# Scan kernel on eight cores: the last layers' TensorE work moved from behind the GRU cell's products to right behind the oscillator's

## The chip, the cores and the metric

One Trainium2 chip, eight cores, each with its own two of the sixteen batch rows; no core waits for another. The time is device microseconds of the slowest core, as the median of several executions. Five engines of a core run their own instruction streams in order and meet at semaphores: TensorE (PE), VectorE (DVE), ScalarE (ACT), GpSimd (POOL) and SyncE (SP), which starts transfers.

## The reference, cut to what matters

Two layers, of which this case concerns the scans over 128 time steps and what runs beside them:

```
# layer 0: oscillator network, four Runge-Kutta stages a step; each stage needs
i_couple = tanh(q) @ coupling.T           # 256 x 256
# then a gated feed-forward on the trace of q, added to x
# layer 1: GRU over the new x
r = sigmoid(i_r + h_r); z = sigmoid(i_z + h_z); n = tanh(i_n + r * h_n)
h_new = (1 - z) * n + z * h               # h_r, h_z, h_n = h @ W_hh
# then, on all h_new: a ternary-weight retention attention, a depth-wise
# convolution over time, and an int8-like feed-forward (weights rounded per row)
```

The attention reads the states in order of time, so that the first 64 steps can be worked off while the scan still runs.

## The kernel before, in words

`attention_stage` does the first attention (about the first 109 us). `scan_stage` then writes, by hand, one instruction order for each engine. Its function `timeline` counts steps `now` from 0 to 134 and in each four stages `i` from 0 to 3; a pair is called a slot, number 4·now + i, 540 in all. In each slot `timeline` calls, in this order: `osc` (one Runge-Kutta stage, slots 0 to 511), `early`, `cell` (a quarter of GRU step now − 7), `gated` (the feed-forward of a tile of four steps, in slots 0 to 11 of every 16), `late`. One of `early` and `late` is `nothing`; the other is `beside`, which issues the last layers' work for the first 64 steps. VectorE has a loop of its own in the same order of slots.

The chain of the oscillator sets the beat: ScalarE takes tanh of the state (`r_th`, L1399), TensorE does twelve coupling products on it (`coupled`, L1501, of which the last four need `r_th_mid`, made on VectorE at L1700), VectorE adds the result to the state (`state`, L1725; L1722 in stage 3), and ScalarE takes the next tanh.

The GRU cell on TensorE (`recurrent`, L1520): stage 0, twelve products for the r gates; stage 1, twelve for the candidate (semaphore `n_done`); stage 2, twelve for the z gates; stage 3, none. VectorE's part in a slot of stage 2 stands in this order: `r_th_mid`, then `reset` (writes `c_rn`, L1763; waits for `n_done` of the slot before), `polynomials` (L1712), `third` (L1745), `candidate` (`c_n_in`, L1769), and only then `state`.

`slots_beside` gives every instruction of the last layers' first half a slot. It walks chains such as projections `qk` (L2122), value projections `v` (L2134), `scores` (L2148 and L2149), `values` (L2169), transposes of y, x3, xq and hq (L2188, L2213, L2227, L2248), `gate_up` (L2236), `down` (L2264); `gaps` tells how many slots a consumer stands behind its producer, by the two engines (1 where it is not listed), and `taken` keeps TensorE's share out of slots in which `gated` is heavy. `last_weights` in the tensor block transposes the rounded weights (L1560) and spreads their scales by products with the identity (L1572), one step in each odd stage from step 8 of the scan.

Of the kernel before, what the change touches and what calls it, by code (L numbers as in the profile page):

```python
# [944 lines left out]
LAG = TILE + TILE_LAG  # L945
# [82 lines left out]
def slots_beside(first):  # L1028
# [3 lines left out]

    slots = {}

    gaps = {("pe", "dve"): 2, ("pool", "dve"): 2, ("dve", "pe"): 0, ("act", "pe"): 0}

    busy = {at for at, matmuls in TILE_SLOTS.items() if matmuls > (12 if at % 4 == 3 else 0)}

# [88 lines left out]
def scan_stage(nc, x1, hidden, tiles, ready, last, layers):  # L1127
# [25 lines left out]
    with ExitStack() as ctx:  # L1153
# [68 lines left out]
        def gates_of(bank, tile):  # L1222
            return ps[:, bank + tile % 2, 0:4 * N].rearrange("p (c s b) -> p c s b", c=4, b=B)
# [56 lines left out]
        LAST_FROM = (2 * FLOAT8_SLOTS // 4 + TILE - 1) // TILE * TILE  # L1280
# [12 lines left out]
        def timeline(osc, cell, gated, early, late):  # L1293

            for now in range(S + LAG):
                for i in range(4):
                    if now < S:
                        osc(now, i)  # L1300
                    early(4 * now + i)
                    if now >= LAG:
                        cell(now - LAG, i)
                    for tile in range(TILES):
                        since = now - (tile + 1) * TILE
                        if 0 <= since < TILE_LAG:
                            gated(tile, 4 * since + i)
                    late(4 * now + i)

        def nothing(slot):  # L1310
            pass

        slots = slots_beside(4 * (HALF_STEPS + LAG + 1))

        END = 4 * (S + LAG)
        slots_after = defaultdict(lambda: END, slots_before_end(END))

        def both_halves(layer, *args):

            return in_slots(itertools.chain(layer(*args, 0, ps, slots), layer(*args, 1, ps, slots_after)))  # L1320
# [161 lines left out]
        def _(pe):  # L1482
# [32 lines left out]
            def recurrent(out, c, t, operands=slice(0, 3)):  # L1515

                for k in range(2):
                    hi = hidden_hi[:, k, t, :]
                    for w, x in ((hh_hi, hi), (hh_mid, hi), (hh_hi, h_mid[:, k]))[operands]:
                        mm = nc.tensor.matmul(out, w[:, k, c * P:(c + 1) * P], x, start=False, stop=True,  # L1520
                                              skip_group_check=True)
                return mm

            def cell(t, i):
                tile, s = t // TILE, t % TILE
                if i == 0:
                    if t > 0:
                        pe.wait_ge(h_ready, t)
                    for c in range(2):
                        recurrent(gates_of(RZ_BANK, tile)[:, c, s, :], c, t, slice(0, 2))  # L1530
                    pe.wait_ge(h_mid_ready, t + 1)
                    for c in range(2):
                        mm = recurrent(gates_of(RZ_BANK, tile)[:, c, s, :], c, t, slice(2, 3))
                    mm.then_inc(r_done, 1)
                elif i == 1:
                    for c in range(2):
                        mm = recurrent(gates_of(N_BANK, tile)[:, c, s, :], 4 + c, t)
                    mm.then_inc(n_done, 1)
                elif i == 2:

                    pe.wait_ge(t_r_ready, t + 1)
                    for c in range(2, 4):
                        mm = recurrent(gates_of(RZ_BANK, tile)[:, c, s, :], c, t)
                    mm.then_inc(z_done, 1)
                if i % 2:
                    last_weights(2 * (t + LAG - LAST_FROM) + i // 2)

            def last_weights(step):

# [98 lines left out]

            pe.wait_ge(prep, PREP)
            beside = both_halves(layers["tensor"], pe)  # L1650
            timeline(osc, cell, gated, nothing, beside)
            beside(END)

        @block.vector
# [1002 lines left out]
```

## Time and profile before

| what | value |
|---|---|
| median of 3 runs | 699.63 us (699.06 to 700.69) |
| the profiled execution | 699.27 us, span 697.2 us of its slowest core |
| spans of the cores | 694.0 to 697.2 us |
| TensorE busy | 599.6 us, 86% of the span, 16006 matmuls |
| VectorE busy | 515.9 us, 74% |
| ScalarE, GpSimd busy | 33%, 50% |

Times in the views below count from the start of the span of the slowest core. The oscillator's first tanh is at 109.33 us and its last, number 512, at 633.31 us. A slot's length is read as the time from the first coupling product (L1501) of one slot to the first of the next.

### The profile page before, as it was taken

To read this page: it belongs to the slowest core of one execution; us is meant where nothing else is said; L and a number is where in the kernel's file an instruction comes from. 1 tells how busy PE (TensorE), PEld (TensorE's weight loads), DVE (VectorE), ACT (ScalarE), POOL (GpSimd) and SP (SyncE) were. 2 spreads that over 40 slices of the span, in tenths; PEclk is the share of its full clock that TensorE was granted. 3 is DMA by queue.
4 is the path that set the end of the run, shared out by engine and by line. 5 is a ranking of instruction groups with operands and counts; after the bars stand their busy time and mean duration, and the time that the engine had idled before them with its cause. 6 is when DMAs were issued, how large, how long until landed. Compare 5 with 4: busy or idle time off the path is not lost.

```text
span 697.2 us, 40786 instructions; the slowest of 8 cores (694.0 to 697.2 us)
## 1 busy us (share of the span) xinstructions
PE 599.6 (86%) x16006; PEld 521.3 (75%) x16006; DVE 515.9 (74%) x3352; ACT 232.6 (33%) x1122; POOL 347.8 (50%) x1372
## 2 busy tenths in 40 slices
PE   7899764688989889988888899999999988988773
PEld 3346543588888888888888889899999888888661
DVE  4564757878888877887777787777777899886745
ACT  2455242223535234423222334332233323332211
POOL 4579794544545444554444454445445455452310
PEclk9999855555555555555555555555555555555557
DMA  6940000000000000000000000000000000000000
GB/s 160 303 145 3 0 2 2 2 5 5 5 5 3 5 5 5 5 4 5 4 4 5 5 5 5 4 5 5 5 5 5 5 5 4 5 5 12 1 1 8
DMA packets 4724, 13.40 MB, mean 19 GB/s; under 512 B 946, under 2 KB 2290, under 8 KB 4404
## 3 DMA queue, kind: packets, MB, share of 16 engines
q1 hardware_dynamic: 4384, 10.60, 5.2%
q8 instruction: 126, 2.06, 1.2%
q14 instruction: 66, 0.54, 0.3%
q10 hardware_dynamic: 148, 0.20, 0.1%
HBM read 10.54 MB, written 0.26 MB: 15 GB/s over the span
## 4 chain that ended last, share of the span: by engine, by line
PE 60%; DVE 11%; ACT 7%; issue 5%; POOL 0%; DVEq 0%; POOLq 0%; ACTq 0%
PE s_ps L1501 28%; PE s_ps L1520 11%; ACT r_th L1399 6%; PE s_ps L1590 5%; PE s_ps L1629 4%; DVE r_later L1725 4%; PE s_ps L1606 2%; PE s_ps L2169 2%; DVE r_last_q L1722 2%; PE s_ps L1491 1%; PE s_ps L2122 1%; PE s_ps L2207 1%; ACT c_n L1464 1%; PE s_ps L1619 1%; PE s_ps L2148 1%
## 5 line engine op out<-in xcount | busy, mean ns | idle before, releaser
L1501 PE MATMUL s_ps<-r_th,w_c_mid 128*128 128x2 bf16 x2048 | 176.9, 170 | 45.5 <-ACT r_th L1399 45.0
L1501 PEld LDWEIGHTS s_ps<-r_th,w_c_mid 128*128 128x128 bf16 x2048 | 135.9, 104 | 72.5 <-ACT r_th L1399 65.7
L1501 PE MATMUL s_ps<-r_th,w_c_hi 128*128 128x2 bf16 x2048 | 166.7, 165 | 0.0
L1520 PE MATMUL s_ps<-hidden,w_hh_hi 128*128 128x2 bf16 x1536 | 145.5, 165 | 3.3 <-DVE hidden L1751 3.3
L1520 PE MATMUL s_ps<-hidden,w_hh_mid 128*128 128x2 bf16 x1536 | 145.3, 165 | 0.0
L1399 ACT ACTIVATE r_th<-r_later 128x4 f32<-128x4 f32 x384 | 79.9, 208 | 192.9 <-DVE r_later L1725 190.9
L1501 PEld LDWEIGHTS s_ps<-r_th,w_c_hi 128*128 128x128 bf16 x2048 | 141.4, 107 | 0.6
L1520 PE MATMUL s_ps<-c_h_mid,w_hh_hi 128*128 128x2 bf16 x1536 | 134.6, 165 | 0.0
L1342 POOL TENSOR_TENSOR r_scaled<-r_coef,r_later 128x8 f32<-128x8 f32 x384 | 78.7, 205 | 110.3 <-DVE r_later L1712 109.9
L1501 PE MATMUL s_ps<-r_th_mid,w_c_hi 128*128 128x2 bf16 x2048 | 126.5, 166 | 0.8 <-DVE r_th_mid L1700 0.3
L1520 PEld LDWEIGHTS s_ps<-hidden,w_hh_hi 128*128 128x128 bf16 x1536 | 122.0, 104 | 3.9 <-DVE hidden L1751 3.6
L1520 PEld LDWEIGHTS s_ps<-hidden,w_hh_mid 128*128 128x128 bf16 x1536 | 122.0, 104 | 0.1
L1700 DVE TENSOR_TENSOR r_th_mid<-r_th 128x4 bf16<-128x4 f32 x512 | 84.5, 165 | 49.4 <-ACT r_th L1399 44.0
L1520 PEld LDWEIGHTS s_ps<-c_h_mid,w_hh_hi 128*128 128x128 bf16 x1536 | 111.5, 104 | 0.1
L1725 DVE SCALAR_TENSOR_TENSOR r_later<-s_ps,r_later 128x16 f32<-128x16 f32 x384 | 67.1, 175 | 46.0 <-PE s_ps L1501 36.0
L1501 PEld LDWEIGHTS s_ps<-r_th_mid,w_c_hi 128*128 128x128 bf16 x2048 | 94.3, 104 | 2.2 <-DVE r_th_mid L1700 0.9
L1348 POOL TENSOR_TENSOR r_terms<-r_scaled,r_first 128x8 f32<-128x8 f32 x256 | 60.3, 236 | 37.2 <-POOL r_scaled L1342 0.4
L1338 POOL TENSOR_TENSOR r_terms<-r_coef,r_first 128x8 f32<-128x8 f32 x128 | 27.3, 213 | 78.1 <-DVE r_first L1738 78.0
L1712 DVE TENSOR_TENSOR_SCAN r_later<-r_later,r_terms 128x32 f32<-128x32 f32 x256 | 57.3, 224 | 3.4 <-POOL r_terms L1348 1.1
L1590 PE MATMUL s_ps<-r_first,w_w 128*128 128x8 bf16 x768 | 57.0, 176 | 0.0
L1590 PE MATMUL s_ps<-g_a_mid,w_w 128*128 128x8 bf16 x768 | 55.5, 167 | 0.0
L1399 ACT ACTIVATE r_th<-r_last_q 128x4 f32<-128x4 f32 x127 | 26.1, 205 | 85.2 <-DVE r_last_q L1722 85.1
(355 smaller groups left out, 1661.2 us busy)
## 6 DMA issues: line engine op xcount, KB each, us to landing
l_w<-in_w_gate_up SPq DMA_DIRECT2D x1, 1408.0 KB, 19.0
g_w_f<-in_gate_w SPq DMA_DIRECT2D x1, 768.0 KB, 7.3
g_w_f<-in_up_w SPq DMA_DIRECT2D x1, 768.0 KB, 9.3
g_w_f<-in_down_w SPq DMA_DIRECT2D x1, 768.0 KB, 10.9
g_ih<-in_w_ih SPq DMA_DIRECT2D x1, 768.0 KB, 12.9
c_w<-in_w_hh SPq DMA_DIRECT2D x1, 768.0 KB, 14.3
l_qkv<-in_w_qkv SPq DMA_DIRECT2D x1, 768.0 KB, 21.2
l_w<-in_w_down SPq DMA_DIRECT2D x1, 704.0 KB, 20.4
```

The costliest lines, as they stand in the source:

```text
L1338: TT(out, coef[:, i], h_i, ALU.mult).then_inc(terms_ready, 1)
L1342: TT(scaled[:], coef[:, i], h_i, ALU.mult).then_inc(scaled_ready, 1)
L1348: TT(out, scaled[:], third_pair[:] if i == 3 else pair(t, 0), ALU.add).then_inc(terms_ready, 1)
L1399: nc.scalar.activation(th[:], q, ACT.Tanh).then_inc(tanh_ready, 1)
L1501: return nc.tensor.matmul(out[:, n * B:(n + 1) * B], w[:, m, n * P:(n + 1) * P], x[:, m], start=False, stop=True, skip_group_check=True)
L1520: mm = nc.tensor.matmul(out, w[:, k, c * P:(c + 1) * P], x, start=False, stop=True, skip_group_check=True)
L1590: mm = nc.tensor.matmul(out[:, c].rearrange("p (s b) -> p s b", b=B), w[:, k, c * P:(c + 1) * P], x, start=c + k + n == 0, stop=True, skip ...
L1606: mm = nc.tensor.matmul(down_ps[:, n], down_w[:, c, n * P:(n + 1) * P], x[:, c, :], start=n == 0 and c == 0 and x is f_hi, stop=True, skip ...
L1629: nc.tensor.matmul(out.rearrange("p s b -> p (s b)"), w[:, k, c * P:(c + 1) * P], x, start=False, stop=True, skip_group_check=True)
L1700: TT(th_mid[:].rearrange("p (c b) -> p c b", c=2), th[:].rearrange("p (c b) -> p c b", c=2), th_hi, ALU.subtract).then_inc(mid_ready, 1)
L1712: nc.vector.tensor_tensor_scan(h_record(t, i + 1).rearrange("p w s -> p (w s)"), q_record(t, i).rearrange("p w s -> p (w s)"), terms_of(t, ...
L1725: STT(out=q_record(t, i + 1)[:, :, 1:STEPS:2], in0=field(t, i).unsqueeze(2).broadcast_to(spread), scalar=A[i], in1=total.unsqueeze(2).broa ...
```

## The change

The `beside` of TensorE moves from `timeline`'s `late` place to its `early` one, and `last_weights` goes ahead of the cell's products in its slot. `gaps` loses the entry that let TensorE use a ScalarE result in the slot in which it is made.

```diff
-    gaps = {("pe", "dve"): 2, ("pool", "dve"): 2, ("dve", "pe"): 0, ("act", "pe"): 0}
+    gaps = {("pe", "dve"): 2, ("pool", "dve"): 2, ("dve", "pe"): 0}
...
             def cell(t, i):
                 tile, s = t // TILE, t % TILE
+                if i % 2:
+                    last_weights(2 * (t + LAG - LAST_FROM) + i // 2)
                 if i == 0:
...
                     mm.then_inc(z_done, 1)
-                if i % 2:
-                    last_weights(2 * (t + LAG - LAST_FROM) + i // 2)
...
-            timeline(osc, cell, gated, nothing, beside)
+            timeline(osc, cell, gated, beside, nothing)
```

The order on TensorE in a slot of stage 1 that holds half of the first `values` unit. Before, from the end of the coupling products; then the same place of the changed kernel. L1501 is the oscillator, L1520 the cell, L2169 `values`.

```order
L1501 MATMUL s_ps<-r_th_mid,w_c_hi 128x2 x4
L1520 MATMUL s_ps<-hidden,w_hh_hi 128x2
L1520 MATMUL s_ps<-hidden,w_hh_mid 128x2
L1520 MATMUL s_ps<-c_h_mid,w_hh_hi 128x2
...
L2169 MATMUL s_ps<-t_v_hi,t_pr 64x16
L2169 MATMUL s_ps<-t_v_mid,t_pr 64x16
L2169 MATMUL s_ps<-t_v_hi,t_pr_mid 64x16
...
L1501 MATMUL s_ps<-r_th,w_c_mid 128x2
```

```order
L1501 MATMUL s_ps<-r_th_mid,w_c_hi 128x2 x4
L2169 MATMUL s_ps<-t_v_hi,t_pr 64x16
L2169 MATMUL s_ps<-t_v_mid,t_pr 64x16
L2169 MATMUL s_ps<-t_v_hi,t_pr_mid 64x16
...
L1520 MATMUL s_ps<-hidden,w_hh_hi 128x2
L1520 MATMUL s_ps<-hidden,w_hh_mid 128x2
L1520 MATMUL s_ps<-c_h_mid,w_hh_hi 128x2
...
L1501 MATMUL s_ps<-r_th,w_c_mid 128x2
```

The six `values` products now stand ahead of the cell's twelve, whose last one carries `n_done`, the semaphore that `reset` of the next slot waits for.

The order on TensorE around the first `gate_up` part, at the end of step 119: before, it closes a slot of stage 2; L1491 is the fill of the oscillator's next bank.

```order
L1520 MATMUL s_ps<-c_h_mid,w_hh_hi 128x2
L2236 MATMUL s_ps<-l_block,f_xqt 128x352 x2
L1501 MATMUL s_ps<-r_th,w_c_mid 128x2
...
L1501 MATMUL s_ps<-r_th_mid,w_c_hi 128x2 x4
L1491 MATMUL s_ps<-r_drive,l_ident 128x64
```

```order
L1520 MATMUL s_ps<-c_h_mid,w_hh_hi 128x2
L1501 MATMUL s_ps<-r_th,w_c_mid 128x2
...
L1501 MATMUL s_ps<-r_th_mid,w_c_hi 128x2 x4
L2236 MATMUL s_ps<-l_block,f_xqt 128x352 x2
L1491 MATMUL s_ps<-r_drive,l_ident 128x64
```

Through the gap that is now 1, it moved into the next slot, of stage 3, which has no cell products. The transposes of x3 (L2213) move by one slot as well, from stage 0 to stage 1, and their copy on ScalarE (`f_x_t`, L2306) with them. All other slots stay as they were; the rows on VectorE, GpSimd and SyncE are the same.

## Rows read from the trace of the kernel before

**Rows 1.** The page: span, and the clock granted to TensorE in 40 slices.
```profile
span 697.2 us, 40786 instructions; the slowest of 8 cores (694.0 to 697.2 us)
...
PEclk9999855555555555555555555555555555555557
```

**Rows 2.** Stretches of 16 slots each: length, busy us of each engine, clock.
```profile
485.86:502.78 16.92, 16.72 (x495) 15.94 (x494) 12.53 (x98) 4.66 (x29) 8.28 (x39) 0.50 0.02 5
307.44:323.32 15.88, 14.14 (x453) 13.22 (x453) 12.20 (x94) 4.76 (x29) 7.94 (x39) 0.50 0.02 5
```

**Rows 3.** Order of time on PE, a stage-2 slot without beside work: start, duration.
```profile
430.00 0.19 PE L1501 MATMUL s_ps<-r_th,w_c_mid 128*128 128x2 bf16 x1
...
430.34 0.17 PE L1520 MATMUL s_ps<-hidden,w_hh_hi 128*128 128x2 bf16 x1
...
430.99 0.18 PE L1501 MATMUL s_ps<-r_th,w_c_mid 128*128 128x2 bf16 x1
```

**Rows 4.** Order of time on DVE in that slot.
```profile
430.05 0.16 DVE L1763 SCALAR_TENSOR_TENSOR c_rn<-c_t_r,s_ps 128x4 f32<-128x4 f32 x1
...
430.36 0.15 DVE L1769 SCALAR_TENSOR_TENSOR c_n_in<-c_rn,s_ps 128x4 f32<-128x4 f32 x1
430.52 0.17 DVE L1725 SCALAR_TENSOR_TENSOR r_later<-s_ps,r_later 128x16 f32<-128x16 f32 x1
```

**Rows 5.** Order of time on PE, the stage-1 slot with the first values products.
```profile
466.15 0.19 PE L1501 MATMUL s_ps<-r_th,w_c_mid 128*128 128x2 bf16 x1 [0.19 <-ACT r_th L1399]
...
466.49 0.17 PE L1520 MATMUL s_ps<-hidden,w_hh_hi 128*128 128x2 bf16 x1
...
466.79 0.17 PE L1520 MATMUL s_ps<-c_h_mid,w_hh_hi 128*128 128x2 bf16 x1
466.88 0.22 PE L2169 MATMUL s_ps<-t_v_hi,t_pr 64*64 64x16 bf16 x1
...
467.30 0.19 PE L1501 MATMUL s_ps<-r_th,w_c_mid 128*128 128x2 bf16 x1
```

**Rows 6.** Order of time on DVE in the slot behind it (stage 2).
```profile
467.21 0.16 DVE L1763 SCALAR_TENSOR_TENSOR c_rn<-c_t_r,s_ps 128x4 f32<-128x4 f32 x1
...
467.81 0.17 DVE L1725 SCALAR_TENSOR_TENSOR r_later<-s_ps,r_later 128x16 f32<-128x16 f32 x1
```

**Rows 7.** DVE in two stage-2 slots where these instructions stand closest.
```profile
459.06 0.14 DVE L1763 SCALAR_TENSOR_TENSOR c_rn<-c_t_r,s_ps 128x4 f32<-128x4 f32 x1
...
459.33 0.14 DVE L1769 SCALAR_TENSOR_TENSOR c_n_in<-c_rn,s_ps 128x4 f32<-128x4 f32 x1
...
575.11 0.15 DVE L1769 SCALAR_TENSOR_TENSOR c_n_in<-c_rn,s_ps 128x4 f32<-128x4 f32 x1
575.23 0.17 DVE L1725 SCALAR_TENSOR_TENSOR r_later<-s_ps,r_later 128x16 f32<-128x16 f32 x1
```

**Rows 8.** Behind the oscillator's end: last candidate product of a step, and the reset.
```profile
635.57 0.17 PE L1520 MATMUL s_ps<-c_h_mid,w_hh_hi 128*128 128x2 bf16 x1
...
635.77 0.16 DVE L1763 SCALAR_TENSOR_TENSOR c_rn<-c_t_r,s_ps 128x4 f32<-128x4 f32 x1 [0.73 <-PE s_ps L1520]
```

**Rows 9.** The list of waits: waiting line, releaser, us in total, times, longest.
```profile
DVE c_rn L1763 <- PE s_ps L1520: 2.9, 6, 0.7
```

**Rows 10.** Order of time on PE around the first gate_up part and the fill.
```profile
599.35 0.75 PE L2236 MATMUL s_ps<-l_block,f_xqt 128*128 128x352 bf16 x2
599.89 0.21 PE L1501 MATMUL s_ps<-r_th,w_c_mid 128*128 128x2 bf16 x1
...
600.75 0.24 PE L1491 MATMUL s_ps<-r_drive_lo,l_ident 128*128 128x64 bf16 x1
600.89 0.19 PE L1501 MATMUL s_ps<-r_th,w_c_mid 128*128 128x2 bf16 x1
```

**Rows 11.** Behind the oscillator's end: the new hidden state, and the next cell products.
```profile
636.86 0.17 DVE L1751 SCALAR_TENSOR_TENSOR hidden<-c_e,c_n 128x4 f32<-128x4 f32 x1
...
637.68 0.21 PE L1520 MATMUL s_ps<-hidden,w_hh_hi 128*128 128x2 bf16 x1
```

## The prediction on record

> **What bounds the kernel now.** I read the page first. The span is 697.2 us, and beyond the first eighth TensorE is granted half of its clock, 1.2 GHz [rows 1]; nothing in the scan depends on a faster state. Then I laid the 512 slots of the oscillator on the order of time and asked of each slot what set its length. A slot without beside work is 0.99 us from coupling product to coupling product [rows 3]: twelve coupling products pass in 0.34 us, VectorE adds the field from 430.52, ScalarE takes tanh, and the next coupling starts at 430.99. That chain is the bound; TensorE has waits in it. VectorE is nearly as tight in stage 2: the reset starts at 430.05, the candidate product at 430.36, and the state right where that ends [rows 4]. Where `beside` adds TensorE work, the slot is bound by TensorE: twelve coupling, twelve cell and six `values` products take 466.15 to 467.30, 1.15 us, and the next tanh has long been there [rows 5]. Sixteen slots of such a stretch take 16.92 us, of a light one 15.88, at the same clock [rows 2]. So the scan is a chain with an occasional excess of TensorE, and a change of order inside a slot can do three things: leave that excess as it is, take a wait out of the chain, or put one in.
>
> **The change, part by part.**
>
> *The same work in another order.* No product, copy or transfer is added or removed, and in a slot TensorE issues the same sum. A slot that TensorE bounds at 1.15 us does so in either order: 0. What is read from a beside product on VectorE stands two slots later, on ScalarE one slot later, and I found no tanh, coupling or state that waits for one of these readers because of the product's lateness; the product coming up to 0.34 us earlier (twelve cell products, [rows 3]) buys nothing: 0. If a reader did delay the chain somewhere, the gain there would be at most that 0.34 us.
>
> *The r and z products late (stages 0 and 2).* The r gates are read on ScalarE in the next slot and by VectorE only in stage 2 after it; the z gates by `update` at the very end of stage 3. Both have more than half a slot of cover: 0. Without the cover they would cost what the candidate costs below.
>
> *The candidate products late (stage 1).* This is the term. `n_done` comes with the last of the twelve cell products. Before, that product starts at 466.79; the next coupling is at 467.30 [rows 5]. Changed, the cell comes last, so its last product starts one issue step before 467.30, 0.03 us, and lasts 0.17 as it does now: it ends at 467.44. A reset that really waited for such a product started 0.03 us after its end (635.57 + 0.17 = 635.74 against 635.77, [rows 8]). So the reset could start at 467.47 or .48 in place of 467.21 [rows 6]. Queued behind it on VectorE are the polynomials, the third pair, the candidate and then the state, which starts at 467.81. How fast can that queue run? At its closest, the candidate starts 0.27 us behind the reset, and the state 0.12 us behind the candidate [rows 7]: 0.39 together, the state at 467.87, 0.06 late. At the spacing of the ordinary slot, 0.47 us (430.52 less 430.05, [rows 4]), it would be at 467.95, 0.14 late. I take 0.06, because in a slot bound by TensorE the polynomials' inputs are there already and nothing spreads the queue. The state's delay passes to tanh and the next coupling in full, as these have no other bound in the slot behind.
>
> How many slots? The stage must be 1 and TensorE full or nearly so: with less beside work than the 0.31 us that a slot has left (0.99 less twice 0.34), `n_done` stays ahead. By the slot numbers that `slots_beside` gives, in stage 1 there are two value projections, four halves of `values` units, four halves of `scores`, the transposes of y, now those of x3, the third gate_up part and one group of hq transposes: 14. The scale products of `last_weights` add one slot in which nothing else covers it; its transposes are too short, the one `qk` projection in stage 1 and two more scale products meet a slot whose `r_th_mid` is late anyway, and where `gated` products follow the cell in the slot, `n_done` is early enough. So 15 times 0.06: +0.9 us. Bounds: 0 at the least, were the queue faster than any row shows; 15 times 0.14, +2.1 us, at the most.
>
> Here a rule of the Trainium skill can be set beside the row. The rows give a product of two columns 0.17 us. "TensorE: Matmul & The Clock Gate", section "Single matmul latency", puts a product at (219 + N)/1.2 ns at the low clock, 184 ns for two columns. An estimate by that page would have `n_done` about 0.02 us later and the sum 0.3 us higher; I keep the row.
>
> *gate_up by one slot.* The first part leaves a stage-2 slot, where it came on top of coupling and cell (599.35 to 599.89, 0.54 us, [rows 10]), for a stage-3 slot with no cell. Two times 0.34 and 0.54 made 1.22; without it that slot is 0.99 and its new one holds 0.34 and 0.54, 0.88 us, under the chain's 0.99: the gain would be 0.23. But the fill of the next bank now stands right behind it: it needs about 0.15 us (its third product starts 0.14 before the coupling, [rows 10]), begins when gate_up ends at 0.88 of the slot and ends at 1.03 or so, past the 0.99 at which coupling could start. I take −0.2 us. Bounds: 0 to −0.25.
>
> *x3 transposes by one slot*: from stage 0 to stage 1, the same load on the same pair of slots, 0, save for the candidate term already counted.
>
> *Behind the oscillator's end* the cell alone runs with `gated` and `down`. The z products now stand behind `down`. A hidden state is ready at 636.86 + 0.17 = 637.03, but TensorE comes to the next cell products at 637.68 [rows 11]: it is 0.65 us behind, and two `down` products of 256 columns are shorter than gate_up's 0.54 for two of 352 [rows 10]. So the z delay hides: 0. At most two steps could lose the difference of that cover, under 0.2 us.
>
> *Sum.* +0.9 − 0.2 = +0.7 us. The profiled execution took 699.27 us, so it would take about 700.0; the median of the runs is 699.63, 0.36 above it, so the prediction is **700.3 us**, 0.1% slower, which a measurement here, good to about 0.2% (1.4 us), would call no change.
>
> **The rivals.**
>
> *Reset waits cost more (slower by over 0.2%).* The place is the same VectorE queue of stage 2. For: today the reset waits for TensorE only 6 times in all, 2.9 us [rows 9], with none of that in the scan's body, so the cover has never been tried; the ordinary spacing gives 0.14 a slot. It decides from (1.4 + 0.2)/15 = 0.11 us a slot. Its time: 699.63 + 2.1 − 0.2 = 701.5 us. Against: spacing of 0.39 is seen. Chance 0.2.
>
> *The change does nothing* because `n_done` is covered: then only gate_up is left, 699.4 us. For: reset has always been free. Against: 467.44 comes later than 467.21. It lies inside "no change". Chance 0.12.
>
> *Faster.* Between products of unlike shapes TensorE pauses: 466.79 to 466.88 is 0.09 where 0.03 is the step [rows 5]. If the pause belonged to the order (cell to beside) and not to the switch itself, some 24 full slots would save 0.06 each, 1.4 us, and with the rest give 698.9 at +0.9, 698.0 if the reset costs nothing. Against: the switch is made the same number of times. Chance 0.05.
>
> *The clock.* TensorE is busy 16.72 of 16.92 us in the full stretch and still at half clock [rows 2]. The same page of the Trainium skill, section "What's actually happening", has a busy array let up to full clock; by that rule a stretch this busy would run at 2.4 GHz, which the row denies. If closing gaps changed this, the full stretches would lose their excess, about 1 us in 16.92 and some 6 us over nine stretches: 694 us. Chance 0.01; I see nothing in the order that would do it.
>
> **How the numbers follow.** The forecast (0.06 a slot, 700.3) has 0.62, the costly reset 0.2, nothing 0.12, the faster ones 0.06. "No change" collects the forecast's 0.62, 0.12 and a part of the costly one that ends below 701.0, 0.02: 0.76. Slower 0.18, faster 0.06. The range runs from 699.2 (nothing, less the runs' own scatter) to 701.5 (the costly reset).
>
> **What would show it.** In the stage-2 slot behind the first `values` half, `c_rn` starts about 0.17 us after the first coupling product, not before it, and is listed as waiting for TensorE; the state is 0.57 after it instead of 0.51. The list of waits should show some 15 more waits of `c_rn`. The slots of stage 1 themselves stay 1.15 and 1.08. The slot that lost gate_up is 0.99, the pair around it 0.2 shorter. The last tanh comes 0.7 us later. I am wrong if the wait appears in other stages (h or t_r), if the full slots change length, or if the stretch behind the last tanh grows.

## The result, and the profile after

| | before | after |
|---|---|---|
| median of 15 runs | 699.63 us (698.52 to 700.81) | 701.15 us (700.18 to 701.89) |
| ratio | | 1.0019, 95% interval 1.0012 to 1.0026 |
| profiled execution, span | 697.2 us | 698.6 us |
| TensorE busy | 599.6 us | 603.0 us |
| VectorE busy | 515.9 us | 517.9 us |

The ratio is +1.3 us (+0.8 to +1.8), so the kernel is a little slower. That is just below the 0.2% (1.4 us) that was called no change; the interval reaches above it. The prediction had 700.3.

The page of the kernel after, span and granted clock; it answers to [rows 1].

```profile
span 698.6 us, 40785 instructions; the slowest of 8 cores (694.2 to 698.6 us)
...
PEclk9555555555555555555555555555555555555556
```

This page is of core 1, that of before was of core 4. The first slices, in which the clock differs, lie in the first attention, where the cores differ among themselves: their mean clock over the span is 0.530 to 0.568 before and 0.520 to 0.565 after. In the scan the clock is 5 tenths in both.

Spans of single cores scatter more than the effect: the first tanh comes anywhere from 106 to 111 us, before and after. So I compared slot by slot instead: the length of each of the slots 0 to 510 and the step to 511, as the median over the eight cores. From core to core nearly every slot agrees within 0.01 us. By this measure the scan after is 1.26 us longer than before, close to what the runs say. The sums of single cores scatter by 0.2 to 0.5 us (standard deviation) around the mean of the eight, so a change of the sum by less than about 0.3 us is hardly told from zero. Single slots are much sharper. Where the 1.26 us lie:

| slots | before | after | sum |
|---|---|---|---|
| 14 stage-2 slots: 150, 158, 166, 334, 342, 366, 374, 390, 406, 414, 422, 430, 486, 510 | 0.99 | 1.05 to 1.06 | +0.88 |
| 382, stage 2 | 1.09 | 1.34 | +0.25 |
| 368, stage 0 | 1.14 | 1.25 | +0.10 |
| 396, stage 0 | 1.26 | 1.16 | -0.10 |
| 478 and 479, the first gate_up part | 1.20 and 1.00 | 0.99 and 1.06 | -0.155 |
| 428 and 429, the x3 transposes | 1.11 and 1.01 | 0.98 and 1.17 | +0.02 |
| 309, 421, 485, wide products in stage 1 | | | +0.13 |
| all others, each under 0.05 or cancelled by its neighbour | | | +0.13 |

Now the queue of one of the 14, slot 366, behind four halves of `scores`. In order of time, first before, VectorE's reset, candidate and state, and the coupling product that opens the next slot. The slot opens at 483.89.

```profile
483.87 0.16 DVE L1763 SCALAR_TENSOR_TENSOR c_rn<-c_t_r,s_ps 128x4 f32<-128x4 f32 x1
...
484.17 0.15 DVE L1769 SCALAR_TENSOR_TENSOR c_n_in<-c_rn,s_ps 128x4 f32<-128x4 f32 x1
484.41 0.18 DVE L1725 SCALAR_TENSOR_TENSOR r_later<-s_ps,r_later 128x16 f32<-128x16 f32 x1
...
484.88 0.19 PE L1501 MATMUL s_ps<-r_th,w_c_mid 128*128 128x2 bf16 x1 [0.19 <-ACT r_th L1399]
```

The same after; the slot opens at 484.67.

```profile
484.85 0.16 DVE L1763 SCALAR_TENSOR_TENSOR c_rn<-c_t_r,s_ps 128x4 f32<-128x4 f32 x1
...
485.12 0.15 DVE L1769 SCALAR_TENSOR_TENSOR c_n_in<-c_rn,s_ps 128x4 f32<-128x4 f32 x1
485.25 0.17 DVE L1725 SCALAR_TENSOR_TENSOR r_later<-s_ps,r_later 128x16 f32<-128x16 f32 x1
...
485.73 0.18 PE L1501 MATMUL s_ps<-r_th,w_c_mid 128*128 128x2 bf16 x1 [0.28 <-ACT r_th L1399]
```

The reset moved from 0.02 ahead of the slot's start to 0.18 behind it, the state from 0.52 to 0.58, the next coupling from 0.99 to 1.06. This is the queue that the prediction described, with its 0.06. The 0.39 from reset to state in the prediction was put together from two different slots; in the scan before, no single slot had less than 0.43. After, all late slots but 382 have 0.41 (here 484.85 to 485.25). The row of the reset shows no wait in brackets: the gap is shorter than what the views name. So the list of waits of after has fewer of them than there are.

```profile
DVE c_rn L1763 <- PE s_ps L1520: 3.6, 11, 0.7
```

Against [rows 9] that is 5 more, not the 15 foretold. The prediction also said that it is wrong if the wait appears in other stages. It does: ScalarE's reader of the r products, before and then after.

```profile
ACT c_t_r L1460 <- PE s_ps L1520: 7.3, 6, 1.5
...
ACT c_t_r L1460 <- PE s_ps L1520: 11.8, 20, 1.2
```

All 14 new waits lie in the scan, 5.1 us together. They cost nothing: the run that moved everything except stage 1 (below) has the same line, 11.8 and 20, and is not slower than before.

The pair that the prediction used as its example, TensorE in the stage-1 slot with the first `values` products (slot 349), and VectorE in slot 350 behind it; it answers to [rows 5, 6].

```profile
466.93 0.18 PE L1501 MATMUL s_ps<-r_th,w_c_mid 128*128 128x2 bf16 x1 [0.19 <-ACT r_th L1399]
...
467.62 0.20 PE L2169 MATMUL s_ps<-t_v_hi,t_pr_mid 64*64 64x16 bf16 x1
467.75 0.19 PE L1520 MATMUL s_ps<-hidden,w_hh_hi 128*128 128x2 bf16 x1
...
468.06 0.17 PE L1520 MATMUL s_ps<-c_h_mid,w_hh_hi 128*128 128x2 bf16 x1
468.09 0.17 PE L1501 MATMUL s_ps<-r_th,w_c_mid 128*128 128x2 bf16 x1
...
468.27 0.16 DVE L1763 SCALAR_TENSOR_TENSOR c_rn<-c_t_r,s_ps 128x4 f32<-128x4 f32 x1 [0.20 <-PE s_ps L1520]
...
468.55 0.15 DVE L1769 SCALAR_TENSOR_TENSOR c_n_in<-c_rn,s_ps 128x4 f32<-128x4 f32 x1
468.67 0.18 DVE L1725 SCALAR_TENSOR_TENSOR r_later<-s_ps,r_later 128x16 f32<-128x16 f32 x1
```

The last candidate product starts 0.03 ahead of the coupling, the reset 0.18 behind it, the state 0.58 behind: each as foretold. But slot 350 holds the other half of the `values` products, TensorE bounds it at 1.15, and it is 1.15 before and after. The late state costs nothing there. Slot 349 itself went from 1.15 to 1.17, and slot 351, the first behind the `values` products, fell by as much.

The stretch of slots 368 to 383, which answers to the first of [rows 2]: length, then busy us of PE, PEld, DVE, ACT, POOL, then clock.

```profile
486.70:504.07 17.37, 16.95 (x496) 16.05 (x494) 12.92 (x98) 4.89 (x29) 8.29 (x39) 0.50 0.02 5
```

It grew from 16.92 to 17.37, at the same clock. Three slots, 382, 368 and 374, make 0.42 of it. In slot 382, VectorE before (the slot opens at 500.72) and after (at 501.76):

```profile
500.62 0.16 DVE L1763 SCALAR_TENSOR_TENSOR c_rn<-c_t_r,s_ps 128x4 f32<-128x4 f32 x1
...
501.18 0.17 DVE L1745 SCALAR_TENSOR_TENSOR r_third<-r_later,r_run_third 128x8 f32<-128x8 f32 x1 [0.23 <-issue]
...
501.33 0.17 DVE L1725 SCALAR_TENSOR_TENSOR r_later<-s_ps,r_later 128x16 f32<-128x16 f32 x1
```

```profile
501.93 0.16 DVE L1763 SCALAR_TENSOR_TENSOR c_rn<-c_t_r,s_ps 128x4 f32<-128x4 f32 x1 [0.21 <-PE s_ps L1520]
...
502.47 0.17 DVE L1745 SCALAR_TENSOR_TENSOR r_third<-r_later,r_run_third 128x8 f32<-128x8 f32 x1 [0.23 <-issue]
...
502.62 0.17 DVE L1725 SCALAR_TENSOR_TENSOR r_later<-s_ps,r_later 128x16 f32<-128x16 f32 x1
```

A pause of 0.23 us that waits for nothing ("issue") stands in this queue in both kernels. Before, the reset was early and the pause cost 0.1 of the slot. After, reset, pause and state are serial, and the whole lateness of the reset (0.27 us, from 0.10 ahead of the slot to 0.17 behind) reaches the state: 1.09 became 1.34. Slot 368 has such a pause too, ahead of `c_e`, which shows 0.17 us before and 0.28 after.

Slot 396, the one that got shorter, holds a pause ahead of `c_h_mid`, which the last four r products of the cell read. VectorE and TensorE, before (the slot opens at 515.18) and after (at 516.54):

```profile
515.61 0.16 DVE L1757 TENSOR_TENSOR c_h_mid<-hidden 128x4 bf16<-128x4 f32 x1 [0.16 <-issue]
...
515.70 0.17 PE L1520 MATMUL s_ps<-hidden,w_hh_mid 128*128 128x2 bf16 x1
515.84 0.26 PE L1520 MATMUL s_ps<-c_h_mid,w_hh_hi 128*128 128x2 bf16 x4
```

```profile
517.00 0.16 DVE L1757 TENSOR_TENSOR c_h_mid<-hidden 128x4 bf16<-128x4 f32 x1 [0.18 <-issue]
...
517.57 0.17 PE L1520 MATMUL s_ps<-hidden,w_hh_mid 128*128 128x2 bf16 x1
517.60 0.24 PE L1520 MATMUL s_ps<-c_h_mid,w_hh_hi 128*128 128x2 bf16 x4
```

Before, the four products start 0.14 behind the product ahead of them where 0.03 is the step, and six `values` products stand behind them in a full slot. After, the `values` products run first and `c_h_mid` is ready in time: 1.26 became 1.16. So the pause is still there, and the new order hides it.

TensorE around the first gate_up part, after; it answers to [rows 10].

```profile
601.53 0.75 PE L2236 MATMUL s_ps<-l_block,f_xqt 128*128 128x352 bf16 x2
602.07 0.26 PE L1491 MATMUL s_ps<-r_drive,l_ident 128*128 128x64 bf16 x1
602.25 0.19 PE L1501 MATMUL s_ps<-r_th,w_c_mid 128*128 128x2 bf16 x1
```

The slot opens at 601.19, gate_up ends 0.88 into it, the fill follows, and the next coupling is at 1.06.

Behind the oscillator's end, the reset's wait, a hidden state and the cell products that read it, which answer to [rows 8, 11]:

```profile
637.27 0.16 DVE L1763 SCALAR_TENSOR_TENSOR c_rn<-c_t_r,s_ps 128x4 f32<-128x4 f32 x1 [0.73 <-PE s_ps L1520]
...
638.74 0.16 DVE L1751 SCALAR_TENSOR_TENSOR hidden<-c_e,c_n 128x4 f32<-128x4 f32 x1
...
639.23 0.17 PE L1520 MATMUL s_ps<-hidden,w_hh_hi 128*128 128x2 bf16 x1
```

Counted from the first coupling product of the oscillator's last slot, this hidden state comes 0.38 us later than before (3.67 against 3.29), as its z products now stand behind `down`; the cell products that read it come 0.05 us later (4.16 against 4.11). From the fourth hidden state behind the oscillator's end on, each comes 0.06 to 0.09 us earlier than before. The cover holds, and the stretch from that coupling product to the end is unchanged within the scatter of the cores (63.62 and 63.38 us).

### The profile page after: what moved, and what is told of

Its sections match the earlier page's. It is cut to its first block, busy times and chain, and to the rows that moved or that the text cites. A ratio compares the mean times of both kernels' runs of the same rounds, so it can differ in the third digit from the quotient of the medians.

```text
span 698.6 us, 40785 instructions; the slowest of 8 cores (694.2 to 698.6 us)
## 1 busy us (share of the span) xinstructions
PE 603.0 (86%) x16006; PEld 525.5 (75%) x16006; DVE 517.9 (74%) x3352; ACT 234.2 (34%) x1122; POOL 347.3 (50%) x1372
## 4 chain that ended last, share of the span: by engine, by line
PE 60%; DVE 11%; ACT 8%; issue 5%; POOL 0%; DVEq 0%; POOLq 0%
PE s_ps L1501 28%; PE s_ps L1520 11%; ACT r_th L1399 6%; PE s_ps L1590 5%; PE s_ps L1629 4%; DVE r_later L1725 4%; PE s_ps L1606 2%; PE s_ps L2169 2%; DVE r_last_q L1722 2%; PE s_ps L1491 1%; PE s_ps L2122 1%; ACT c_n L1464 1%; PE s_ps L2207 1%; PE s_ps L1619 1%; PE s_ps L2148 1%
## 5 line engine op out<-in xcount | busy, mean ns | idle before, releaser
L1501 PE MATMUL s_ps<-r_th,w_c_mid 128*128 128x2 bf16 x2048 | 175.2, 169 | 46.2 <-ACT r_th L1399 45.6
L1501 PEld LDWEIGHTS s_ps<-r_th,w_c_mid 128*128 128x128 bf16 x2048 | 134.9, 104 | 67.9 <-ACT r_th L1399 62.7
L1501 PE MATMUL s_ps<-r_th,w_c_hi 128*128 128x2 bf16 x2048 | 166.5, 165 | 0.0
L1520 PE MATMUL s_ps<-hidden,w_hh_hi 128*128 128x2 bf16 x1536 | 147.4, 166 | 3.4 <-DVE hidden L1751 3.3
L1520 PE MATMUL s_ps<-hidden,w_hh_mid 128*128 128x2 bf16 x1536 | 145.3, 165 | 0.0
L1501 PEld LDWEIGHTS s_ps<-r_th,w_c_hi 128*128 128x128 bf16 x2048 | 140.1, 106 | 0.0
L1520 PE MATMUL s_ps<-c_h_mid,w_hh_hi 128*128 128x2 bf16 x1536 | 134.6, 165 | 0.0
L1520 PEld LDWEIGHTS s_ps<-hidden,w_hh_hi 128*128 128x128 bf16 x1536 | 124.0, 105 | 6.6 <-DVE hidden L1751 3.6
L1501 PE MATMUL s_ps<-r_th_mid,w_c_hi 128*128 128x2 bf16 x2048 | 126.5, 166 | 0.8 <-DVE r_th_mid L1700 0.3
L1520 PEld LDWEIGHTS s_ps<-hidden,w_hh_mid 128*128 128x128 bf16 x1536 | 123.6, 105 | 0.3
L1520 PEld LDWEIGHTS s_ps<-c_h_mid,w_hh_hi 128*128 128x128 bf16 x1536 | 111.5, 104 | 0.0
L1725 DVE SCALAR_TENSOR_TENSOR r_later<-s_ps,r_later 128x16 f32<-128x16 f32 x384 | 67.3, 175 | 42.2 <-PE s_ps L1501 30.7
L1501 PEld LDWEIGHTS s_ps<-r_th_mid,w_c_hi 128*128 128x128 bf16 x2048 | 94.2, 104 | 2.3 <-DVE r_th_mid L1700 1.1
```

The lines of the kernel that those rows point to most:

```text
L1501: return nc.tensor.matmul(out[:, n * B:(n + 1) * B], w[:, m, n * P:(n + 1) * P], x[:, m], start=False, stop=True, skip_group_check=True)
L1725: STT(out=q_record(t, i + 1)[:, :, 1:STEPS:2], in0=field(t, i).unsqueeze(2).broadcast_to(spread), scalar=A[i], in1=total.unsqueeze(2).broa ...
```

## The experiments

The theory to test: products that run ahead of the candidate products make the reset late, and the reset, standing first in VectorE's queue, makes the state late. Rivals: the loss is a matter of the moved readers or of the other stages; or of where the reset stands, whether the products are late or not. All ratios are against the kernel before, run on the same chip in the same session; "slots" is the change of the summed slot lengths, as above, and is read from one profile each.

**Everything moved except in stage 1.**

```diff
-                if i % 2:
+                if i == 3:
                     last_weights(2 * (t + LAG - LAST_FROM) + i // 2)
...
                     mm.then_inc(z_done, 1)
+                if i == 1:
+                    last_weights(2 * (t + LAG - LAST_FROM) + i // 2)
...
-            timeline(osc, cell, gated, beside, nothing)
+            timeline(osc, cell, gated, lambda slot: beside(slot) if slot % 4 != 1 else False, lambda slot: beside(slot) if slot % 4 == 1 else False)
```

> The changed kernel, but in slots of stage 1 the last layers' products and last_weights stand behind the cell again; stages 0, 2 and 3 stay as changed. Theory (the late candidate products stall VectorE's queue of stage 2): the reset of every stage-2 slot is back within 0.06 us of the first coupling product, the fifteen stage-2 slots that grew by 0.04 to 0.07 us (and the one that grew by 0.25) are back at the length of before, and what stays is gate_up's move, -0.15 us: 0.1 to 0.3 us below the kernel before between first and last tanh, ratio 0.9995 to 1.0000. Rival (the order itself costs TensorE time, or the late r and z products do): 0.5 us or more of the 1.26 us stays.

Measured: 699.07 us, ratio 0.9990 (0.9981 to 0.9999), slots -0.21 against before and -1.47 against after. The 14 slots, 382 and 368 are back within 0.03 us of their lengths of before. So stages 0, 2 and 3 may be turned round at no cost, and what remains is the gate_up gain, -0.10 in slot 396 and -0.15 in slot 431, with small changes the other way. It has the lowest ratio in this study, by 0.1%, which is under what was called measurable.

**Only stage 1 moved, on the kernel before.**

```diff
             def cell(t, i):
                 tile, s = t // TILE, t % TILE
+                if i % 2:
+                    last_weights(2 * (t + LAG - LAST_FROM) + i // 2)
...
                     mm.then_inc(z_done, 1)
-                if i % 2:
-                    last_weights(2 * (t + LAG - LAST_FROM) + i // 2)
...
-            timeline(osc, cell, gated, nothing, beside)
+            timeline(osc, cell, gated, lambda slot: beside(slot) if slot % 4 == 1 else False, lambda slot: beside(slot) if slot % 4 != 1 else False)
```

> The kernel before, but with only stage 1 changed: there the last layers' products and last_weights stand ahead of the cell; other stages and the gaps are as before. Theory: all the reset stalls and none of the gate_up gain: +1.1 to +1.4 us between first and last tanh, ratio 1.0015 to 1.0022. Rival (other stages cost too): below +0.8 us.

Measured: 701.75 us, ratio 1.0030 (1.0019 to 1.0041), slots +1.74. The same slots grew by the same 0.06 to 0.07, slot 382 by 0.25, 368 by 0.11. The sum is above the expected +1.1 to +1.4, and the ratio above the expected 1.0022. The gain of slot 396 is absent, which explains 0.10; that of gate_up is absent too, but the expectation had allowed for it. The rest, 0.2 or more, lies in changes too small to name. With the run above, the whole loss is in stage 1.

**Only the gap, on the kernel before.**

```diff
-    gaps = {("pe", "dve"): 2, ("pool", "dve"): 2, ("dve", "pe"): 0, ("act", "pe"): 0}
+    gaps = {("pe", "dve"): 2, ("pool", "dve"): 2, ("dve", "pe"): 0}
```

> The kernel before with only the entry for ScalarE to TensorE taken out of the gaps: the first gate_up part and the transposes of x3 move by one slot, all behind the cell as before. Theory: the slot that loses gate_up is 0.2 us shorter, the next up to 0.06 longer for the fill, x3's pair of slots about 0: -0.1 to -0.2 us. Rival (gate_up's gain was owed to its place ahead of other work): 0.

Measured: 700.39 us, ratio 1.0004 (0.9995 to 1.0013), slots 0.00. The slots that the gap touches did about what they do in the full change: 478 -0.215, 479 +0.06, 428 -0.13, 429 +0.11, 430 +0.03; and 431 became shorter by 0.155. Together that is -0.30, and the unnamed rest of the slots gave +0.3 back, which is within the scatter of such sums. The expected -0.1 to -0.2 us is neither shown nor excluded: in the runs the gap is worth nothing that can be told from zero.

Slot 431 shows a second way in which the late reset costs, which the prediction did not have. VectorE's polynomials of stage 2 stand behind the reset; GpSimd reads them and makes the terms (`r_terms`) of the polynomials of stage 3, whose result the state of stage 3 needs. GpSimd and VectorE in slot 431 of this run (it opens at 552.07), and of the kernel after (at 553.14):

```profile
552.03 0.21 POOL L1348 TENSOR_TENSOR r_terms<-r_scaled,r_third 128x8 f32<-128x8 f32 x1 [0.43 <-POOL r_scaled L1342]
552.34 0.22 DVE L1712 TENSOR_TENSOR_SCAN r_fourth<-r_later,r_terms 128x32 f32<-128x32 f32 x1
```

```profile
553.28 0.21 POOL L1348 TENSOR_TENSOR r_terms<-r_scaled,r_third 128x8 f32<-128x8 f32 x1 [0.43 <-POOL r_scaled L1342]
553.59 0.22 DVE L1712 TENSOR_TENSOR_SCAN r_fourth<-r_later,r_terms 128x32 f32<-128x32 f32 x1 [0.31 <-POOL r_terms L1348]
```

The 0.43 us in brackets is 0.14 in nearly every other step, so GpSimd bounds this slot. With the late reset both rows stand 0.18 later in the slot (-0.04 and 0.27, against 0.14 and 0.45), and the slot is 1.25 in place of 1.06. In the full change that takes back the 0.155 that the gap gives.

**The reset one place later wherever the slot before is full, on the kernel after.** In 16 slots of stage 2 the reset now stands behind the polynomials; everything on TensorE stays as changed, so the candidate products are as late as before this edit.

```diff
+            FULL = {4 * 39 + 1} | {at for name, at in slots.items() if at % 4 == 1 and at < 4 * S and (
+                name[0] in ("qk", "v", "scores", "values", "gate_up", "hq_turned") or name in ("y_turned", "x3_turned"))}
...
-                    if t >= 0 and i == 2:
+                    late_reset = 4 * now + 1 in FULL
+                    if t >= 0 and i == 2 and not late_reset:
                         reset(t)
...
                             polynomials(now, i)
+                    if t >= 0 and i == 2 and late_reset:
+                        reset(t)
```

> The changed kernel, with VectorE's reset behind the polynomials only in those 16 stage-2 slots whose slot before is of stage 1 and holds last layers' products (or the one scale product of step 39); elsewhere as changed. TensorE's order and the late candidate products stay. Theory: 13 or more slots of 1.05 to 1.06 us go back to 0.97 to 1.00 and the one of 1.34 to 1.25, no ordinary slot grows: the sum over the slots is 0.0 to 0.3 us above the kernel before, ratio 0.9998 to 1.0005. Rival (late candidate products cost in another way too, as through the candidate's own reader on ScalarE): 0.5 us or more of the 1.26 us stays.

Measured: 699.34 us, ratio 1.0000 (0.9991 to 1.0009), slots -0.33 against before and -1.59 against after. VectorE in slot 366 again, which opens at 483.60:

```profile
483.55 0.22 DVE L1712 TENSOR_TENSOR_SCAN r_later<-r_later,r_terms 128x32 f32<-128x32 f32 x1
483.77 0.16 DVE L1763 SCALAR_TENSOR_TENSOR c_rn<-c_t_r,s_ps 128x4 f32<-128x4 f32 x1
483.85 0.17 DVE L1745 SCALAR_TENSOR_TENSOR r_third<-r_later,r_run_third 128x8 f32<-128x8 f32 x1
483.97 0.16 DVE L1769 SCALAR_TENSOR_TENSOR c_n_in<-c_rn,s_ps 128x4 f32<-128x4 f32 x1
484.09 0.17 DVE L1725 SCALAR_TENSOR_TENSOR r_later<-s_ps,r_later 128x16 f32<-128x16 f32 x1
```

The reset is again at 0.17 behind the slot's start, yet the state is at 0.49, since the polynomials used the time in which the reset had to wait. Of the 14 slots only 150 and 166 still show their 0.06; they were not in the set, because the prediction had taken them for free. So 12 came back, where 13 or more were expected. Slot 382 keeps 0.16 of its 0.25, as expected. Slot 431, whose polynomials now start early, is 0.98, 0.23 below before, and by it the sum lies under the expected 0.0 to +0.3. This decides it for those 12 slots: the late product alone costs nothing, the instructions queued behind the waiting reset do.

**The reset behind the polynomials in every slot**, on the kernel after and on the kernel before. The same edit to each:

```diff
-                    if t >= 0 and i == 2:
-                        reset(t)
                     if now < S:
                         if i % 2 == 0 or wide:
                             polynomials(now, i)
+                    if t >= 0 and i == 2:
+                        reset(t)
```

> The changed kernel, with VectorE's reset of stage 2 one place later, behind the polynomials; TensorE's order stays as changed, so the candidate products are as late as before this edit. Theory (the reset's wait holds up what stands behind it): the polynomials run during the wait, the stage-2 slots that grew by 0.06 us lose most of that (0.00 to 0.02 left), the stage-2 slot at 1.34 us loses up to 0.15, ordinary stage-2 slots within 0.02 of 0.99; together -0.5 to -1.0 us against the changed kernel, if the ordinary ones do not grow. Rival (TensorE's products themselves are what is late for the chain): no slot changes. Rival 2 (the later reset delays the candidate in all 120 stage-2 slots): each 0.02 to 0.05 longer, up to +5 us.

> The kernel before, with VectorE's reset behind the polynomials in every stage-2 slot; TensorE as before. Control for the run that had both edits: if the growth of ordinary stage-2 slots seen there is the price of this order, the same slots grow here by 0.03 to 0.06 us, near 1.5 us together, ratio 1.0015 to 1.0027. Rival (the growth came from the two edits together): under 0.5 us.

Measured: on after, 701.36 us, ratio 1.0022 (1.0012 to 1.0032), slots +1.36 against before and +0.09 against after, where -0.5 to -1.0 was expected if the ordinary slots did not grow; on before, 702.87 us, ratio 1.0047 (1.0033 to 1.0060), above the expected 1.0027, slots +1.59. On after the full slots came back to 0.99, as in the run above, but some 30 ordinary stage-2 slots became 0.03 to 0.06 longer each, and one (190) 0.10. On before it is the same with some 33 slots. Where nothing is late, the reset is better first. So my hope of a version with both was right only for the full slots. Of the 3.3 us by the runs on before, the slots show 1.6; there were four runs, and I leave the rest open.

**20 spare instructions on VectorE, on the kernel after.** This asks what the pauses in slots 382 and 368 are.

```diff
             dve.wait_ge(prep, PREP)
+            spare = sb("r_spare", [P, 40])
+            for n in range(20):
+                nc.vector.memset(spare[:, 2 * n:2 * n + 2], 0.0)
```

> The changed kernel with 20 small memsets of a spare tile on VectorE ahead of the scan, and nothing else; they write nothing that is used. Theory (VectorE pauses for 0.2 to 0.45 us at fixed places of its instruction stream, and the slot that grew by 0.25 us holds such a place): the pauses come 20 instructions earlier in the program, so the slots of 1.34 us and 1.25 us are back at 1.09 and 1.0 to 1.15 and other slots, about two steps earlier, grow; the slots of 1.05 to 1.06 us stay. Rival (the long slot comes from the order of work in it): it stays at 1.34. The 20 memsets themselves cost up to 1.5 us ahead of the first tanh.

Measured in one run: 702.6 us beside 698.96 for before; slots +2.26 against after, of which 0.27 in slot 0. VectorE in slot 46 and then slot 382 (lines below the edit count 3 more, so L1748 is L1745, L1766 is L1763 and L1728 is L1725):

```profile
159.56 0.23 DVE L1715 TENSOR_TENSOR_SCAN r_later<-r_later,r_terms 128x32 f32<-128x32 f32 x1
160.02 0.17 DVE L1748 SCALAR_TENSOR_TENSOR r_third<-r_later,r_run_third 128x8 f32<-128x8 f32 x1 [0.23 <-issue]
...
502.69 0.16 DVE L1766 SCALAR_TENSOR_TENSOR c_rn<-c_t_r,s_ps 128x4 f32<-128x4 f32 x1 [0.22 <-PE s_ps L1520]
...
503.09 0.17 DVE L1728 SCALAR_TENSOR_TENSOR r_later<-s_ps,r_later 128x16 f32<-128x16 f32 x1
```

The pause left slot 382, which is 1.07 now, and slot 368 is 0.99. Slot 396, which has lost its pause too, is 1.16 as in after: with the new order the pause had cost nothing there. Pauses turned up elsewhere, as here in slot 46 (0.99 in after, 1.24 now), and 15, 60, 74 and more. The reset's lateness is untouched. So the pause belongs to the place in the instruction stream, not to the work in the slot. Numbering every record of VectorE in the trace, its sequencer's too, the pauses that show come in before and after at numbers such as 315, 443, 1467, 1596, 1851, 2107, 2364, 2491, 3003, 3131 and 3515: each 59 or 60 above a multiple of 128. In this kernel, 20 instructions on in the work, the numbers are the same. Between them are other such numbers where nothing shows; I take it that VectorE would have waited there anyway. The DMA packets of the trace speak for that. Queue 14 brings instructions in packets of 8192 bytes, 64 bytes for each of 128 instructions. In the scan VectorE comes to such a number 35 times, and each time, whether a pause shows or not, one of these packets starts 0.4 to 1.0 us later; that holds on every core of every run here.

**128 spare instructions**, which by that count must bring every pause back to the instruction it had in after.

```diff
+            spare = sb("r_spare", [P, 256])
+            for n in range(128):
+                nc.vector.memset(spare[:, 2 * n:2 * n + 2], 0.0)
```

> The changed kernel with 128 spare memsets (two elements each) on VectorE ahead of its part of the scan; in the kernel with 20 of them the scan's slots summed to 2.2 us more than in the changed kernel, and other slots were long. Theory (VectorE pauses at every 128th instruction of its stream, so the pauses fall where the count of instructions puts them): a shift by 128 puts each pause back on the instruction that has it in the changed kernel. The slots' sum is within 0.3 us of the changed kernel's, slot 382 is 1.34 and slot 368 1.25 us again, and the slots that were new in the kernel with 20 more (46, 60, 74, 103, 117 and so on, at 1.2 to 1.3) are back at about 1.0. Rival (any spare work ahead of the scan costs something, or the place of the code in memory matters with a period of 256): the long slots are others again, the sum 1 us or more above. The memsets, at 16 ns each, take about 2 us ahead of the scan; if the first tanh waits for them, the time of the whole is that much longer and the slots' sum is not.

Measured: 704.31 us, ratio 1.0065 (1.0051 to 1.0078), slots +3.09 against after, of which 3.07 in slot 0 alone. All other 510 slots are within 0.025 us of after's, one by one, and sum to 0.02. VectorE at the start, and in slot 382:

```profile
110.18 3.04 DVE L1687 MEMSET r_spare<- 128x2 f32 x120
...
505.12 0.16 DVE L1766 SCALAR_TENSOR_TENSOR c_rn<-c_t_r,s_ps 128x4 f32<-128x4 f32 x1 [0.21 <-PE s_ps L1520]
...
505.65 0.17 DVE L1748 SCALAR_TENSOR_TENSOR r_third<-r_later,r_run_third 128x8 f32<-128x8 f32 x1 [0.23 <-issue]
```

The first row is the whole cost: the memsets take 3.0 us in front of the first `r_th_mid`, where I had expected them to be paid ahead of the first tanh. The second and third are after's slot 382 again, pause included. 128 more instructions leave the scan's pattern as it was, 20 more change it by 2 us.

**2 spare instructions on the version that leaves stage 1 as before.**

```diff
+            spare = sb("r_spare", [P, 4])
+            for n in range(2):
+                nc.vector.memset(spare[:, 2 * n:2 * n + 2], 0.0)
```

> The kernel with TensorE's beside work early except in stage 1 (0.9990 of the kernel before), with 2 spare memsets on VectorE ahead of the scan. Theory (pauses at every 128th instruction of VectorE): with a shift of two instructions about as many pauses fall under a wait as before; laid over the trace of that kernel, the pauses that show come to 1.4 us instead of 1.8, so the slots' sum is 0.2 to 0.5 us less, and the ratio 0.9984 or so. Rival (the places are not set by the count): the sum is that of the kernel without the two, within 0.1 us, ratio 0.9990.

Measured: 700.99 us, ratio 1.0024 (1.0015 to 1.0033), slots +1.82 against the version without the two: 0.40 in slot 0, 1.42 spread over others. I had the sign wrong. The places moved as the count says, but my estimate of what a pause costs at each place did not hold. An example from slot 147, first without, then with the two (lines +2 and +5, so L1724 and L1727 are both L1722 of before, and L1781 is L1779):

```profile
262.23 0.16 DVE L1724 SCALAR_TENSOR_TENSOR r_last_q<-s_ps,r_fourth 128x4 f32<-128x4 f32 x1
262.66 0.16 DVE L1781 SCALAR_TENSOR_TENSOR c_e<-c_t_z,c_diff 128x4 f32<-128x4 f32 x1 [0.27 <-issue]
```

```profile
261.29 0.17 DVE L1743 SCALAR_TENSOR_TENSOR r_first<-r_fourth,r_lowest_h 128x4 f32<-128x4 f32 x1
261.74 0.16 DVE L1727 SCALAR_TENSOR_TENSOR r_last_q<-s_ps,r_fourth 128x4 f32<-128x4 f32 x1 [0.28 <-PE s_ps L1501]
```

Without them, the pause stands behind the state and holds up `c_e`, and with it the next `r_th_mid`: slot 148 is 1.24. With them it stands on the state itself, slot 147 is 1.22 and slot 148 is 0.99. Note the bracket in the last row: the view puts the gap down to the coupling products, which were done long before; an inferred releaser can hide a pause of this kind.

## Why the prediction was right, and where its sizes were off

*The bound* was read rightly: no slot changed its length except where VectorE's queue or a moved product touches it, and the clock is the same 0.50 in the stretch of slots 368 to 383. The exceptions are slots with a pause (368, 396) and slot 431, which GpSimd bounds. The part of the candidate products is settled by two runs from opposite sides: without it the loss is gone (0.9990), and with it in place but the queue behind the reset rearranged it is gone as well (1.0000).

*Same work, other order: 0.* Right in sum for full slots (350 at 1.15; 349 at 1.17, which 351 gives back). It left out two things. Work that runs ahead of the cell can cover a late `c_h_mid`: slot 396, -0.10. And a wide product, 128 columns or more, makes most slots that hold it 0.046 longer and the next 0.047 shorter when it runs ahead of the cell. In pairs this cancels. In stage 1 the neighbour's gain is taken by the late reset: 309, 421 and 485, +0.13 together.

*r and z late: 0.* Right: with both turned round and stage 1 left alone nothing was lost. But the cover is thinner than "more than half a slot" reads: ScalarE does wait for the r products, 14 times more than before. The prediction had named such a wait as a sign that it was wrong, and it was no such sign, since an engine off the chain may wait.

*Candidate products late: 0.06 in each of 15 slots, +0.9.* The mechanism is right and so is the 0.06. Of the 15 slots named, 12 grew by it, 0.76 together. Two, 350 and 398, cost nothing, because they are full themselves; the prediction said that the state's delay "passes to tanh and the next coupling in full, as these have no other bound in the slot behind", and for its own example that did not hold. One, 382, cost 0.25. And two that the prediction had excluded because their `r_th_mid` is late, 150 and 166, cost 0.06 each. In sum +1.13 against +0.9; this is the mis-sized term, and the one slot with the pause is the larger part of the difference. Beside it stands slot 431, where the late polynomials cost 0.18 through GpSimd; the prediction followed the queue to the state of stage 2 alone. The table shows only +0.03 there, as the gap alone would have made the slot 0.155 shorter. That the 0.06 came out so closely is in part luck: it rests on a spacing of 0.39 that no single slot had shown, and 0.41 was measured.

*Slot 368, +0.10* stood nowhere in the prediction. It holds a pause too, two slots behind a slot whose state is late.

*gate_up by one slot: -0.2.* Measured -0.155: the gain in the slot that lost it is 0.215, and the fill behind it ends at 1.06, not 1.03, because it took 0.18 (602.07 to 602.25) and not 0.15. The gap's other effect, the shorter slot 431, was not foreseen.

*x3 by one slot: 0.* Right, +0.02. *Behind the oscillator's end: 0.* Right, with the hidden state 0.38 later and the next cell products 0.05.

*What it would show.* The example slot and the tail are as foretold, and the stage-1 slots but for small growths (349, 421 and 485). The waits of ScalarE for the r products were not foretold. The list of waits is not (5 more, not 15), since a wait this short is not listed. The last tanh came 1.26 us later, counted from the first, and not 0.7.

*The rivals.* "Reset waits cost more" ended at 0.14 a slot; 14 slots at 0.06 speak against it, and the one dear slot has another cause. "Does nothing" is out by the interval. "Faster" by a pause that belonged to the order: no full slot got shorter but 396, which has another cause, and the gap at the switch between kinds of products is still there, 467.62 to 467.75 in slot 349. "The clock": unchanged.

What stays open: about +0.1 us in changes of single slots too small to name, and why GpSimd takes 0.43 us in slot 431 between two instructions that stand 0.14 apart in nearly every other step.

## What to carry to other kernels

When an in-order engine's first instruction of a round waits for a producer that the edit makes later, count what is queued behind it up to the one that the loop depends on, and try to put an independent instruction ahead of the waiting one, only in the rounds where the producer is late. Before multiplying by the number of places, look at each place for another bound that already hides the delay or a gap that will add to it. And when a kernel is bound by one engine's short instructions, an edit worth under 0.3% can be outdone by where that engine's pauses happen to fall: compare the long slots one by one before crediting the edit.

## What the runs showed of the hardware

VectorE pauses at every 128th instruction of its stream. The pause shows as 0.16 to 0.3 us of idle time put down to "issue", where no wait covers it. An instruction packet of 8192 bytes, 64 bytes for each of 128 instructions, starts 0.4 to 1.0 us after each of these places, 35 times in the scan of every core. A shift of the stream by 20 instructions changed the scan by 2.0 us outside slot 0, one by 2 instructions by 1.4, and one by 128 by 0.02. The Trainium skill, "Runtime: NRT & Kernel Launch", section "Instruction fetch mechanics", has each engine's instructions fetched in blocks of 256 and the crossing "mostly hidden". The traces agree that instructions come in blocks; but on VectorE the block is 128 instructions by the count and by the packets' size, and in this scan the crossing is not always hidden, since the queue ahead of the state is nearly without gaps, as in [rows 4].

A memset of two columns took 16 ns each in a run of 20 (0.32 us) and 25 ns each in one of 120 (3.04 us): in the long run most of the first 30 started 7 to 11 ns apart, and from there on 26 to 29 ns apart.
